# Turning the normalised x by DMA in a fused attention and feed-forward kernel

**Profile.** The page is one execution under the profiler, slowest core; times in us unless marked ns, Lnnn a source line. Parts: engine busy times, 40 slices in busy tenths (PEclk is TensorE's granted clock), DMA queues, the critical chain, the costliest instruction groups (busy, mean ns, idle before and its releaser), DMA issues.

```text
span 1459.9 us, 26532 instructions
## 1 busy us (share of the span) xinstructions
PE 1361.1 (93%) x10084; PEld 779.4 (53%) x10084; DVE 1181.3 (81%) x1921; ACT 966.2 (66%) x2027; POOL 361.9 (25%) x454
## 2 busy tenths in 40 slices
PE   5899999999999999989999999999999319999999
PEld 5667777777766677654444444444444104444444
DVE  7978899999999988866888887888899998655441
ACT  7988989898989888764422224999889883222200
POOL 1555555555555555510111110000000000000000
PEclk9999999999999999999999999999999759999999
DMA  6011111212211111144333333766789999666632
GB/s 254 30 59 59 67 73 74 73 74 73 74 68 47 56 45 45 56 148 161 107 136 117 129 118 137 253 242 242 253 309 321 405 394 358 226 234 237 219 101 87
DMA packets 101567, 224.89 MB, mean 154 GB/s; under 512 B 8768, under 2 KB 21184, under 8 KB 99776
## 3 DMA queue, kind: packets, MB, share of 16 engines
q1 hardware_dynamic: 100864, 219.00, 42.1%
q10 hardware_dynamic: 576, 4.19, 0.8%
HBM read 140.32 MB, written 82.84 MB: 153 GB/s over the span
## 4 chain that ended last, share of the span: by engine, by line
PE 33%; DVE 10%; issue 6%; ACT 5%; DMA 2%; SPq 0%; POOL 0%; POOLq 0%; ACTq 0%; DVEq 0%
PE ffn_banks L1322 17%; PE ffn_banks L1300 16%; DVE qg L1647 4%; ACT qg L1434 2%; DVE ffn_peaks L1524 2%; DMA ffn_ring<-gates_dram 2%; ACT ffn_ring L1438 1%; ACT ffn_rest L1379 1%; DVE ffn_rest L1645 1%; DVE ffn_ring L1625 1%; DVE ffn_rest L1624 0%; DVE ffn_wide L1517 0%; DMA signs_dram<-qg 0%; ACT ffn_ring L1362 0%; DVE ffn_rises L1522 0%
## 5 line engine op out<-in xcount | busy, mean ns | idle before, releaser
L1300 PE MATMUL ffn_banks<-ffn_wide,ffn_rest 128*128 128x512 f16 x2304 | 498.6, 379 | 1.4 <-DVE ffn_wide L1517 1.4
L1300 PEld LDWEIGHTS ffn_banks<-ffn_wide,ffn_rest 128*128 128x128 f16 x2304 | 225.5, 98 | 274.4 <-issue 2.0
L1322 PE MATMUL ffn_banks<-ffn_rest,ffn_wide 128*128 128x512 f16 x1152 | 248.8, 379 | 0.8 <-DVE ffn_wide L1682 0.8
L647 ACT ACTIVATE qg<-score_banks,neg_max 128x128 f32<-128x128 f32 (+1 forms) x512 | 208.4, 463 | 5.0 <-DVE neg_max L518 5.0
L1322 PEld LDWEIGHTS ffn_banks<-ffn_rest,ffn_wide 128*128 128x128 f16 x1152 | 112.6, 98 | 136.8 <-DVE ffn_wide L1682 1.1
L421 POOL TENSOR_TENSOR qg<-qg,per_sum 128x256 f32<-128x256 f32 x127 | 110.1, 867 | 232.7 <-DVE per_sum L522 232.7
L1477 ACT ACTIVATE ffn_u_steps<-ffn_ring,ffn_scales 128x1024 int16<-128x1024 f32 x48 | 55.0, 1148 | 151.3 <-DMA ffn_ring<-ups_dram 133.6
L1379 ACT ACTIVATE ffn_rest<-ffn_banks,ffn_row_back 128x1024 f32<-128x1024 f32 x66 | 72.8, 1104 | 90.4 <-PE ffn_banks L1300 86.8
L423 POOL TENSOR_TENSOR qg<-qg,per_sum 128x512 f32<-128x512 f32 x127 | 132.6, 1044 | 0.0
L647 ACT ACTIVATION_READ_ACCUMULATOR qg<-score_banks,neg_max 128x1 f32 x512 | 128.6, 251 | 0.0
L656 ACT ACTIVATE pt<-ring_banks 128x512 f32<-128x512 f32 x128 | 72.5, 622 | 30.1 <-PE ring_banks L798 30.1
(11 more groups left out here) (204 smaller groups left out, 2659.6 us busy)
## 6 DMA issues: line engine op xcount, KB each, us to landing
ffn_ring<-ups_dram SPq DMA_DIRECT2D x44, 512.0 KB, 5.9
ups_dram<-ffn_rest SPq DMA_DIRECT2D x42, 512.0 KB, 3.7
ffn_wide<-ups_dram SPq DMA_DIRECT2D x13, 1024.0 KB, 14.0
gates_dram<-ffn_rest SPq DMA_DIRECT2D x24, 512.0 KB, 2.6
ffn_ring<-gates_dram SPq DMA_DIRECT2D x24, 512.0 KB, 4.8
signs_dram<-qg SPq DMA_DIRECT2D x24, 512.0 KB, 4.5
qg<-signs_dram SPq DMA_DIRECT2D x48, 256.0 KB, 7.5
ffn_rest<-w_parts_dram SPq DMA_DIRECT2D x36, 256.0 KB, 4.5
```

What stands on the lines that cost most here:

```text
L647: last = act.activation(prob[:, s % 2, h, lo:hi], score_banks[:, h, lo:hi], ACT.Exp, bias=neg_max[:, s % 2, part, h:h + 1], accum_out=row_ ...
L1300: last = pe.matmul(banks[:, pair_of(s), half, :], w[:, m % 2, wp, c, :], xq[:, xp, n, c, :], start=(k == 0), stop=(k == 3 * DC - 1))
L1322: last = pe.matmul(down_banks[:, g % 2, t, :], oq[:, g % 2, op, m, t * P:(t + 1) * P], w_down[:, wp, wk, c], start=(start and k == 0), sto ...
```

**Old kernel.**

- time, median of 3 runs: 1466.08 us (1464.41 to 1467.42)
- the profiled execution's own time: 1461.69 us
- its span in the profile: 1459.9 us
- PE busy: 1361.1 us (93%)
- VectorE busy (DVE): 1181.3 us (81%)
- ScalarE busy (ACT): 966.2 us (66%)
- GpSimd busy (POOL): 361.9 us (25%)
- mean granted TensorE clock: 0.978

**Reference program.**

```python
def act_qdq(x):                       # one scale for the whole tensor
    scale = jnp.maximum(jnp.max(jnp.abs(x)) / 32767.0, 1e-12)
    return jnp.clip(jnp.round(x / scale), -32768.0, 32767.0) * scale

x = x + attn(_layernorm(x), ctx, ctx, Wq, bq, Wk, bk, Wv, bv, Wo, bo)   # 16 heads of 32, rope, causal
h = act_qdq(_layernorm(x))
up   = act_qdq(h @ lpbq_dequant(w_up).T)                                # 512 -> 1536
gate = act_qdq(h @ lpbq_dequant(w_gate).T)
sig  = fixed_qdq_u16(jax.nn.sigmoid(gate))
o = act_qdq(act_qdq(gate * sig) * up)
x = x + o @ lpbq_dequant(w_down).T
```

**Patch.** From batch 3 on (`FROM_TOKENS`), ScalarE writes the queries' normalised x into the PSUM bank itself, still by tokens; high and low parts go from there into a new fp16 tile `xs`, and a transposing DMA of 128 x 1024 fp16 elements for each 128 tokens turns both into `xt`. From batch 4 on (`BY_ROWS`) the second norm is written straight into the feed-forward's buffer by tokens (`x_rows`), with no transpose and no eviction; the feed-forward rounds and splits these tiles by tokens and turns each part of a 512-token tile with a transposing DMA of 128 x 2048 elements. Gate's first two chunks of weights are interleaved, piece by piece, so that each new tile is used twice. Steps of the lines are moved to suit, the load of the next x goes to the end of SyncE's round, and some semaphores are merged or shared between the two halves.

```diff
 GATE_LAG = 3
+BY_ROWS = 4
+FROM_TOKENS = 3
...
-ACT_LINE = ("xn2_0-2 Vev0 pte3-1 exps0 xn2_1-2 othi3-1 xn0+2 ytev0-2 Vev1 raw3 pte0 exps1 othi0 cthi0+2 cthi1+2 "
-            "raw0+1 ytev1-2 exps2 pte1 xthi0+2 raw1+1 whi othi1 pte2 exps3 xthi1+2 xn1+3 raw2+1 othi2")
-DVE_LINE = ("otlo2-1 max0 rope2 wqb recip0 wqc otlo3-1 ctlo1+1 peak-2 max1 rope3 bn0+3 recip1 bn1+3 otlo0 max2 "
+ACT_LINE = ("xn2_0-2 Vev0 pte3-1 exps0 xn2_1-2 othi3-1 ytev0-2 Vev1 raw3 pte0 exps1 othi0 cthi0+2 cthi1+2 "
+            "raw0+1 ytev1-2 exps2 pte1 xn0+2 xthi0+2 raw1+1 whi othi1 pte2 exps3 xn1+2 xthi1+2 raw2+1 othi2")
+DVE_LINE = ("otlo2-1 max0 rope2 wqb recip0 wqc otlo3-1 ctlo1+1 peak-2 max1 rope3 bn0+2 recip1 bn1+2 otlo0 max2 "
             "x2_0-1 ctlo0+2 recip2 rope0+1 xtlo0+2 x2_1-1 wlo otlo1 max3 rope1+1 recip3 xtlo1+2 wqa+1")
-POOL_LINE = "stat+2 stat2-2 norm3-1 norm0 wdeq res-1 norm1 norm2"
+POOL_LINE = "stat2-2 norm3-1 norm0 wdeq res-1 norm1 stat+2 norm2"
 GATE_STEPS = ("wqa", "wqb", "wqc", "wdeq", "WT", "whi", "wlo")
...
         b = i + lag - (GATE_LAG if name in GATE_STEPS else 0)
+        if name in ("YT", "ytev") and b >= BY_ROWS:
+            continue
...
 
+        def normed_again(i):
+            return xn2 if i < BY_ROWS else x_rows[:, i // 2, TT * (i % 2):TT * (i % 2 + 1), :]
+
         @block.sync
         def _(sp):
             def load_x(i):
-                if i > 0:
+                if i > FROM_TOKENS:
+                    for t in range(TT):
+                        await_full(sp, "XT", t, i - 1)
+                elif i > 0:
                     sp.wait_ge(xn_ready, 2 * i)
...
+
+            def turn_x(t, i):
+                if not FROM_TOKENS <= i < BATCH:
+                    return
+                await_full(sp, "QK", GROUPS - 1, i - 2)
+                await_free(sp, "XT", t, i)
+                sp.dma_start_transpose(xt[:, i % 2].rearrange("p s c t -> p (s c) t")[:, :, t * P:(t + 1) * P],
+                                       xs[:, t].rearrange("p s d -> p (s d)")).then_inc(x_turned[t], 16)
...
                     sp.dma_start(x2_tiles[i - 1], x2[:, :, :]).then_inc(x2_stored, 16)
+                if i >= 1 and i + 3 < BATCH:
+                    load_x(i + 3)
+                turn_x(1, i + 2)
             sp.wait_ge(x2_stored, 16 * BATCH)
             sp.wait_ge(parts_stored, 16 * IC)
...
-                                      xt[:, i % 2, 0, :, g * P:(g + 1) * P], ALU.subtract).then_inc(emptied[b], 1)
+                    if i >= FROM_TOKENS:
+                        dve.tensor_tensor(xs[:, g, 1, :], banks[:, b, :], xs[:, g, 0, :], ALU.subtract).then_inc(emptied[b], 1)
+                    else:
+                        dve.tensor_tensor(xt[:, i % 2, 1, :, g * P:(g + 1) * P], banks[:, b, :].rearrange("p (c o) -> p c o", c=DC),
+                                          xt[:, i % 2, 0, :, g * P:(g + 1) * P], ALU.subtract).then_inc(emptied[b], 1)
                 if name == "ctlo":
...
                 if name == "xn":
                     act.wait_ge(stat_ready, i + 1)
-                    act.activation(xn[:, g, :], x_in[:, g, :], ACT.Identity, bias=shift[:, g:g + 1],
-                                   scale=rstd[:, g:g + 1]).then_inc(xn_ready, 1)
+                    if i >= FROM_TOKENS:
+                        b, n = BANK["XT", g, i, 0]
+                        act.wait_ge(emptied[b], n)
+                        act.activation(banks[:, b, :], x_in[:, g, :], ACT.Identity, bias=shift[:, g:g + 1],
+                                       scale=rstd[:, g:g + 1]).then_inc(filled[b], 1)
+                    else:
+                        act.activation(xn[:, g, :], x_in[:, g, :], ACT.Identity, bias=shift[:, g:g + 1],
+                                       scale=rstd[:, g:g + 1]).then_inc(xn_ready, 1)
...
                     b = await_full(act, "XT", g, i)
+                    if i >= FROM_TOKENS:
+                        if i > FROM_TOKENS:
+                            act.wait_ge(x_turned[g], 16 * (i - FROM_TOKENS))
+                        act.activation(xs[:, g, 0, :], banks[:, b, :], ACT.Copy).then_inc(x_hi, 1)
+                        continue
                     act.activation(xt[:, i % 2, 0, :, g * P:(g + 1) * P], banks[:, b, :].rearrange("p (c o) -> p c o", c=DC),
                                    ACT.Copy).then_inc(x_hi, 1)
...
+                if name == "XT" and i < FROM_TOKENS or name in ("YT", "WT"):
                     b = open_bank(name, g, i)
...
+                            if i < FROM_TOKENS:
+                                await_free(pe, "XT", t, i)
+                            else:
+                                pe.wait_ge(x_turned[t], 16 * (i - FROM_TOKENS + 1))
                     cols = slice(g * P, (g + 1) * P)
...
 U_RING = 9
+TURNED = BY_ROWS * SEQ // N
+GATE_ORDER = [PIECES * (t % 2) + t // 2 for t in range(2 * PIECES)] + list(range(2 * PIECES, NP))
...
         x_steps = ring(0, 8, I16, "p (b c t) -> p b c t", b=2, c=DC)
+        x_lows = ring(0, 8, F16, "p (b c t) -> p b c t", b=2, c=DC)
...
                 if m >= 2:
-                    sp.wait_ge(filled, PIECES * (m - 1))
+                    sp.wait_ge(filled, 2 * PIECES - 1 if m == 2 else PIECES * (m - 1))
                 sp.dma_start(w[:, m % 2], io["w_parts"][m]).then_inc(w_in[m % 2], 16)
+
+            def turn_x(n):
+                sp.wait_ge(xq_ready, n + DC)
+                for part, src in enumerate((x_highs, x_lows)):
+                    sp.dma_start_transpose(xq[:, part, n].rearrange("p c (r t) -> p (c r) t", t=P),
+                                           src[:, n % 2].rearrange("p c t -> p (c t)")).then_inc(x_turned[n % 2], 16)
...
             for s in range(NP):
+                if s < PIECES - 1:
+                    turn_x(2 * s + 2)
+                    turn_x(2 * s + 3)
                 if s == SUM_SLOTS[1] - 2:
                     load_set(1)
-                if s % PIECES == 0 and s > 0:
+                if s == 2 * PIECES - 1:
+                    load_w(2)
+                if s % PIECES == 0 and s > PIECES:
...
                     n = 2 * j + half
-                    if m == 0 and n > 0:
+                    if m == 0 and 0 < n < TURNED:
                         pe.wait_ge(xq_ready, n + DC)
+                    elif m == 0 and n > 0:
...
                     return
-                if n >= 2:
+                if n >= TURNED + 2:
+                    act.wait_ge(x_turned[n % 2], turned_already + 32 * ((n - TURNED) // 2))
+                elif n >= 2:
                     act.wait_ge(xq_ready, n - 1 + DC - 1)
-                act.activation(x_steps[:, n % 2], xt_in[:, n], ACT.Copy, scale=sc["x_per"]).then_inc(x_rounded, 1)
+                if n < TURNED:
+                    act.activation(x_steps[:, n % 2], xt_in[:, n], ACT.Copy, scale=sc["x_per"]).then_inc(x_rounded, 1)
+                else:
+                    act.activation(x_steps[:, n % 2].rearrange("p c (r f) -> p r c f", f=P),
+                                   x_rows[:, n].rearrange("p r (c f) -> p r c f", f=P), ACT.Copy,
+                                   scale=sc["x_per"]).then_inc(x_rounded, 1)
 
             def evacuate_last(s):
...
+            act.wait_ge(row_backed, 1)
             round_x(0)
             round_x(1)
             for s in range(NP):
                 if s + 1 < PIECES:
                     round_x(2 * s + 2)
+                if s == 0:
+                    round_x(3)
+                evacuate(s)
+                if 0 < s < PIECES - 1:
                     round_x(2 * s + 3)
-                evacuate(s)
...
                 dve.wait_ge(x_rounded, n + DC)
+                if n >= TURNED:
+                    link(dve.tensor_copy(x_highs[:, n % 2], x_steps[:, n % 2]))
+                    dve.tensor_tensor(x_lows[:, n % 2], x_steps[:, n % 2], x_highs[:, n % 2], ALU.subtract).then_inc(xq_ready, 1)
```

More of the change, by code:

```diff
@@ L127 @@
              "exps0 hi4 raw2 cthi1+1 cthi0+1 raw3 xthi1+1 hi5 xthi0+1 Vev1 exps1 Vev0 xn0+2 raw0+1 pte0 sumc+2 "
-             "othi0 exps2 pte1 raw1+1 xn1+2 othi1 xthi0+2 sumc+3 xthi1+2 exps3 pte2 cthi1+2 cthi0+2 raw2+1 othi2 "
-             "xn1+3")
+             "othi0 exps2 pte1 raw1+1 xn1+2 othi1 xthi0+2 sumc+3 xthi1+2 exps3 pte2 cthi1+2 cthi0+2 raw2+1 othi2")
 DVE_BEGIN = ("bn1 bn0 dsum0 rs dsum1 scale0 ctlo0 lo1 xtlo0 lo0 ctlo1 xtlo1 lo2 bn1+1 lo3 rope0 bn0+1 max0 rope1 "
              "scale1 scale2 bn1+2 bn0+2 lo4 recip0 ctlo1+1 max1 xtlo1+1 ctlo0+1 xtlo0+1 rope2 recip1 rope3 max2 "
-             "otlo0 rope0+1 recip2 lo5 max3 otlo1 xtlo0+2 xtlo1+2 scale3 bn1+3 bn0+3 recip3 rope1+1 ctlo0+2")
+             "otlo0 rope0+1 recip2 lo5 max3 otlo1 xtlo0+2 xtlo1+2 scale3 recip3 rope1+1 ctlo0+2")
 POOL_BEGIN = "stat+1 norm0 stat+2 norm1 norm2"
-SUM_AT = (("raw", 0), ("raw", 1))
 LATE_SETS = [(2 * k - 3, k) for k in range(2, BATCH // 2)]
@@ L138 @@
 for i, k in LATE_SETS:
-    ACT_AFTER[i, SUM_AT[0][0], SUM_AT[0][1]] = [("sumc", 0, 2 * k)]
```

(82 more changed lines are left out.)

2 lines of the change are left out of this document (removed).

**Predicted.** The prediction took TensorE to pace attention and the feed-forward's start. From 1466 us it took 16.5 us gained in attention and added 2 us for the feed-forward's transfers: about 1451 us, range 1437 to 1480.

**Effect.** Change in run time: +1.2%.

The changed kernel takes 1483.43 us (median of 4 runs, 1481.65 to 1484.55) against 1466.75 us (4 runs) of the kernel before on the same chip: ratio 1.0121, 95% interval 1.0109 to 1.0134. It is slower by 16.7 us, where 1451 us had been forecast. The two profiles lie further apart than the medians, 1481.3 and 1459.9 us of span or 21.4 us: the one before is of a run of 1461.69 us, 5.1 us under its median, the one after of a run of 1483.06 us, 0.4 us under.

What follows compares the result with a forecast made beforehand.

Steps and rivals of the forecast that it cites:

- TensorE sets the pace in attention, so 50 groups of transposes, 22 us, are worth 16 to 17 us: Attention: TensorE, busy 98.02 of 100 us, paces; 50 groups of 0.44 us removed save 22 us, 16 to 17 after latencies.
- kept a quarter of the gain: Attention: with VectorE then at 95%, latencies of the softmax chain were expected to keep a quarter of the 22 us.
- The turns of attention's tiles are hidden: Attention: each tile's DMA turn is asked for a round ahead, some ten microseconds, so it should stay hidden.
- The feed-forward loses 2 us: Feed-forward start: two 512-token tiles every 10 us or so need four 512 KB transfers, which barely fit; 2 us charged.
- strongest way to the other side: Feed-forward: twelve 8 us transposing transfers in series take 96 us against about 42, ending near 1503 us; slower overall had 0.22.

**Why the prediction was wrong.**

The forecast was 1451 us; 1483.43 us was measured, 16.7 us more than before. The main cause of that is the start of the feed-forward: from the rounding of x to the down projection the kernel needs 583.03 us instead of 566.10, 16.9 more. Two terms of the forecast's sum failed, about equally: a gain of 16.5 us in attention that did not come, and a charge of 2 us in the feed-forward that came out at 16.9.

**"TensorE sets the pace in attention, so 50 groups of transposes, 22 us, are worth 16 to 17 us": this step failed.** Without the groups TensorE's busy time fell by 19.3 us in 400 and its waits for GpSimd and ScalarE rose by 19.2, while ten of attention's sixteen batches took 379.4 us instead of 375.8 and its end moved from 641.68 to 646.13 us. In the changed kernel TensorE's work does not set the pace. With 24 of the groups, the second norm's, back on TensorE (and gate's weights asked for earlier) ten batches took 380.8 us and attention ended at 646.91; with the other 26, the queries', back and their steps where they stood before, ten batches took 378.0 us and it ended at 647.03. Each time 8.8 us of TensorE's work came back in ten batches, and they moved them by 1.3 us and by -1.5. The forecast saw VectorE at 95% and kept a quarter of the gain for it; it took VectorE's 9% of idle time for room, where it was waits for ScalarE and TensorE within a fixed order of steps. That the kernel before was not paced by TensorE isn't shown: its TensorE waited 7.2 us in 400, and no run takes the transposes out of its own order of steps.

**What took the gain away: the order of small steps, which the change also moved.** It puts two sums over the context, 1.3 us of ScalarE each, side by side ahead of a group's exponentials, in every second batch; VectorE then waits up to 2.2 us for the row sums. With the sums apart again ten batches took 374.3 us and attention ended at 639.20. The change also makes the high part of the queries' x right after its norm, and VectorE waited 9.7 us in 400 for it; with VectorE's low part one step later, ten batches took 373.8 us and attention ended at 639.19. In both kernels no engine has less to do, so 6.9 us hung on the order alone. Either one repaired gives an end 2.5 us earlier than before the change, which is all that was seen of a gain. The forecast looked at neither: it counted the steps that went away and not the places of those that moved. That VectorE's round is what sets the pace then is argued and not shown: VectorE is busy 91% before and after, and no run took work off it.

**"The turns of attention's tiles are hidden": right.** Without the 26 transfers the kernel took 1484.32 us, and attention ended at 645.76.

**"The feed-forward loses 2 us": the size was wrong by eight times.** From rounding to the down projection it lost 16.9 us, of which up to about 5 may be spread, as the profile before is of one of that kernel's shorter runs. The loss has two halves, each shown by a kernel:

- 8.8 us (9.7 of the whole time) are a request in the wrong place. Two chunks of weights alternate, so the third can be asked for only after seven of eight pieces, at the very slot where SyncE also asks for 3072 KB of up's raw weights. That load went first, the 256 KB chunk took 12.33 us in the chain, and TensorE waited 9.22 us. With the two requests exchanged the kernel took 1473.77 us. The forecast never looked at this load.
- 8.7 us are tiles that come late from the transposing transfers. With these tiles turned by TensorE as before, and the weights asked for first, the stage took 565.54 us and the kernel 1466.30, though its gate chunks alternate. The forecast had named this danger, and charged 2 us on the condition that a turn cost no more than a plain store's 3.7 or a load's 5.9 us. A turn took 4.7 us to land, within that; what the forecast lacked was SyncE's time to issue one, 1.7 to 4.4 us, with four in a row for each pair of tiles, and that a new tile's rounding waits for the turn of the tile before last. With the weights asked for first, TensorE waited 5.7 us for turned tiles (0.63 + 3.60 + 0.30 + 1.13), which is not all of the 8.7; its granted clock was 0.83 from 660 to 670 us, behind the 3.60 us wait, part of it at the lower level, 1.2 GHz. How much of the rest that clock took isn't measured.

The forecast's "strongest way to the other side" was twelve transfers of 8 us one after another, 96 us, and an end near 1503. It was right in kind for the second half, and too high in size: the twelve took 36 us, from the first request at 654.49 to the last landing at 690.82. It named nothing of the first half or of attention.

Left open: whether the gains of the two repairs in attention add up, and what would end its rounds then. No kernel tried both. If they did add up, much of the forecast's gain would have been there and lost to the order of steps.

**What to carry to other kernels.**

Before work is taken off an engine that is busy 98%, look at which waits would take its place: in a fixed order of steps an engine at 91% has no free 9% if its idle time is made of short waits for others, and each step put ahead of such a wait is paid (here 6.9 us for either of two). List the steps that a change moves, and not only those that it removes. Where a change alternates buffers, list every transfer that falls due at the moment of the later release, and ask for the small one that the pacing engine needs first. Price a transfer by the issuing queue's time as well as the time to land, where several stand in a row.

**What the hardware showed.**

These lines are of the changed kernel. Busy time by stretch (the last two numbers are the mean busy share of the 16 DMA engines and GB/s), first while the feed-forward's tiles are turned, then with plain transfers alone:

```profile
656.00:672.00 16.00, 12.59 (x51) 5.00 (x49) 6.36 (x7) 5.54 (x4) 0.00 (x0) 0.89 1.10 198
700.00:708.00 8.00, 0.00 (x0) 0.00 (x0) 5.83 (x11) 0.00 (x0) 2.10 (x2) 0.61 1.05 386
```

The 16 DMA engines are full in both (shares of 1.10 and 1.05), but turning moves 198 GB/s where plain transfers move 386. The Trainium skill, "DMA: Bandwidth & Descriptors", section "Latency and other measured facts", puts a transposing transfer at 261 GB/s where its middle dimension isn't contiguous and at 350 to 400 GB/s where it is; what this trace shows is below both. Its transposing transfers (SyncE's time for each in ns, least, median and most, and in the feed-forward the time to land), in attention and in the feed-forward:

```profile
L337 SPq DMA_TRANSPOSE xt<-xs x26: 1232/1232/1342, 96.2 to 557.6; - x26
```

```profile
L1158 SPq DMA_TRANSPOSE ffn_wide<-qg x6: 1751/2107/4392, 654.5 to 684.0; - x6
L1158 SPq DMA_TRANSPOSE ffn_wide<-ffn_ring x6: 1658/2456/3713, 658.9 to 686.0; - x6
...
DMA to landing us min/median/max: 4.3/4.7/6.4
```

SyncE is held 1.23 us by one of 128 x 1024 elements and 1.7 to 4.4 us by one of 128 x 2048, where most plain requests take it 0.3 to 0.6 us.

VectorE's product with the rotation tables took 2.97 us instead of 1.22 (its median) while a GpSimd sum over 1024 elements ran (VectorE, then GpSimd):

```profile
343.41 2.97 DVE L529 TENSOR_TENSOR turns<-qg,tables 128x1024 f32<-128x1024 f32 x1
```

```profile
342.94 2.35 POOL L427 TENSOR_TENSOR x_res<-x_res,bias_row 128x1024 f32<-128x1024 f32 x1
```

The Trainium skill, "SBUF — State Buffer", section "SBUF: two separate sides", says that the pair of ports which VectorE and GpSimd share is an exclusive lock: of a VectorE step with two inputs in SBUF and a GpSimd step that reads SBUF, the one that starts first has it for its whole instruction. The trace agrees: VectorE's time grew by 1.75 us, most of the 1.88 us for which GpSimd's sum still ran when the product started. Before the change the same sum met another VectorE step in most batches, so over attention VectorE's busy time stayed nearly the same, 554.1 and 555.6 us.
